# A four-layer attention / mixture-of-experts / linear-attention kernel on one core: who scales the gathered expert results, what order the linear stage takes, where the second layer's weights are split, and when the first large loads start

## The chip, the core and the metric

One NeuronCore of a Trainium2 chip runs the whole program. TensorE (PE) multiplies matrices, VectorE (DVE), ScalarE (ACT) and GpSimd (POOL) work on rows, and SyncE (SP) issues most of the DMAs. The metric is device time in microseconds (us); lower is better.

## The reference, cut to what matters

```python
x = layernorm(x + banded_attention(x))            # 16 heads, window of 32; inside: residual + projection
x = layernorm(x + experts_0(x))                   # 16 experts, top 4, exact gelu, biases
x = layernorm(x + linear_attention(x))            # out + alpha * (reads @ W_read.T), itself with a residual
x = layernorm(x + experts_1(x))                   # 8 experts, top 2, silu(g) * u, no biases

# the two steps that the change touches most:
fused = jnp.sum(w[..., None] * sel, axis=2)       # four expert results per token, each by its router weight
reads = ... tril-decayed (x x^T) (x W_write^T) ...# over 512 tokens of each of 8 batches
```

x has the shape (8, 512, 128) in float32. A token of a layer with experts goes to K0 = 4 (or K1 = 2) of them.

## The kernel before, in words

The token rows lie 128 to a partition tile, four tiles (T = 4) to each of the 8 batches (B). Everything that needs accuracy beyond bfloat16 is split in a high and a low bfloat16 part, weights too: ACT casts a chunk of 512 columns to the high part (`w_hi`), and POOL or DVE subtracts it from the raw chunk for the low part (`w_lo`). The raw chunks come one at a time into `w_raw`, which has two places. The first layer has 32 chunks, the second 24.

Five stages follow each other, each engine running its own program, with semaphores between them:

1. **Attention** over 8 batches of 5 windows (`body`). Beside it the 32 chunks of layer 0 are loaded and split, and each token's row is scattered by POOL into the regions of its experts (`paced_scatter`). Ahead of it SP issues the first loads (L433 to L469): four that the start waits for (`loaded_x`: the rows of batch 0, constants, gamma, beta), nine small ones (`loaded`), then five with the large ones (`loaded_later`: the rows of batches 1 to 7, a second part of the constants), then the masks. ACT issues four more (L1213 to L1216), the last of them `cb`, 736 KB.
2. **Experts of layer 0** (`expert_tiles(0)`), in tiles of 256 rows and groups of four tiles (`RING = 4`). PE does the outputs of tile j and then the hidden layer of tile j + 2; ACT does gelu and takes the outputs of PSUM into `ysb` (`take_out`); DVE splits the hidden values (L935, L936); POOL scatters the results by token (L705); SP loads row numbers and transposed rows.
3. **Linear attention** over 8 batches (`linear_body` on each engine), with the sum of the four gathered expert results ahead of it and the routing of layer 1 behind it. The steps of batch b in each engine's program order are
   - PE: reads of b (L1766), transposes of `x2w` of b + 1 (`turn_x2`, L1748) and of `x1f` of b (`turn_x1`, L1644), score block 0 of b + 1 (L1752), router logits of b (L1650), score blocks 1 to 3, values (L1757), ranks.
   - DVE: y3 and its statistics (L993, L763), `x2_apply(b + 1)` (L978), x1f (L1008), half of `combine(b + 2)` (L958, L963), one `decay_of` (L987), the router's choice, the second `decay_of`, weights, ranks and slots (`sidx`, L880), the last two `decay_of`, the other half of `combine`, `y_stats`.
   - ACT: the copies of x2 and x1 (L1375, L1392), the high part of the rows, two weight chunks, `spread`, `route`, `keep`, the copy of the values (L1379), the third weight chunk (L1386).
   - POOL: rstd3 (L658), the last three scatters of batch b - 1 (`FIRST = 5`), the low part of the rows (L646), three weight chunks (L664), five scatters of b (L639), rstd2 of b + 2 (L633).
   - SP: the gather of b + 2 (1 MB, L536), then raw weight chunks, each behind a wait for the low part of the chunk two before it.
4. **Experts of layer 1** (`expert_tiles(1)`), the same pattern, with PE waiting first for all 56 chunks.
5. **The last sums, the last layernorm and the stores.**

`combine` multiplies and adds in one DVE instruction for each of 16 pieces of 128 x 128, each on top of the one before:

```python
ins = dve.scalar_tensor_tensor(out=y[:, t, :], in0=gat0[:, par, t, k, :],
                               scalar=wsel[:, t, k:k + 1], in1=before, op0=ALU.mult, op1=ALU.add)
```

The order within each engine is written by hand; no planner orders it.

Of the kernel before, what the change touches and what calls it, by code (L numbers as in the profile page):

```python
# [52 lines left out]
CPB_1 = (CHUNKS - CHUNKS_0) // B  # L53
# [10 lines left out]
DVE_STEPS_1 = 20  # L64
# [17 lines left out]
TILES = max_tiles(E0, K0)  # L82
FIN = 4
# [34 lines left out]
def program(nc, x_in, w_all, wq_s, wk_s, wv_t, wo_t, gamma, beta, keys_t, rw_t, rb, b1, b2,  # L118
            w_write, w_read_t, decay, log_alpha, wr, const, const_b, out):
    ctx = ExitStack()  # L120
    with ctx:
# [8 lines left out]
        def sem(name):  # L130
# [135 lines left out]
        wsel = sb("wsel", [P, T, K0])  # L266
# [51 lines left out]
        (loaded_x, loaded, loaded_w, loaded_act, loaded_later, hi_done, lo_done, pool_step, dve_step, routes_ready, init_done, var_ready, rstd_ready, gated, gated_high,  # L318
# [3 lines left out]
         stored, keys_ready, wc_ready, gamma_ready, decay_ready, expd_ready,  # L322
         y2_ready, var3_ready, rstd3_ready, x2_ready, x2_turned, x2_copied, vv_ready, vv_copied,
         ws_ready, decayed, reads_ready, y3_ready, comb_done, out_ready, yf_ready, dlog_ready, x1_spread,
         to_init, masks_in, logits_taken) = [
            sem(n) for n in (
                "loaded_x loaded loaded_w loaded_act loaded_later hi_done lo_done pool_step dve_step routes_ready init_done var_ready rstd_ready gated gated_high "
# [3 lines left out]
                "stored keys_ready wc_ready gamma_ready decay_ready expd_ready "  # L331
                "y2_ready var3_ready rstd3_ready x2_ready x2_turned x2_copied vv_ready vv_copied "
                "ws_ready decayed reads_ready y3_ready comb_done out_ready yf_ready dlog_ready x1_spread "
# [19 lines left out]
        scaled = sem("scaled")  # L353
        scattered1 = pair_of("scattered1_")
# [77 lines left out]
        def _(sp):  # L432
# [3 lines left out]
            for dst, src in [(keys_sb[:, 0, :], keys_t), (keys_sb[:, 1, :], rw_t), (rb_sb[:, :], rb.to_broadcast([P, E0])),  # L436
# [33 lines left out]
            with sp.Fori(1, CHUNKS_0 // 2 + 1) as c:  # L470
# [14 lines left out]
            def expert_tiles(n):  # L485
# [28 lines left out]

                def group(g):
# [3 lines left out]
                    for u in range(RING):  # L519
# [5 lines left out]
                        load_rows(rows[u + (0 if first else RING)], u)  # L525

# [18 lines left out]
            for b in range(B):  # L545
# [3 lines left out]
                for c in range(CHUNKS_0 + CPB_1 * b + 2, min(CHUNKS_0 + CPB_1 * (b + 1) + 2, CHUNKS)):  # L549
                    sp.wait_ge(lo_done, c - 1)  # L550
# [190 lines left out]
        def _(dve):  # L741
# [248 lines left out]
            def linear_body(b, i, par, prev, nxt, nxt2):  # L990
# [7 lines left out]
                if nxt:  # L998
                    x2_apply(b + 1)
# [898 lines left out]
```

## Time and profile before

| | us |
|---|---|
| median of three runs | 1001.55 |
| lowest and highest | 998.93 and 1002.11 |
| the profiled execution | 1000.16 |
| its span, first to last instruction | 998.3 |
| busy in the span: PE / DVE / ACT / POOL | 733.8 / 654.9 / 488.2 / 545.2 |

### The profile page before, as it was taken

The numbers are of one execution on the slowest core, as the hardware profiler recorded it, in microseconds if no ns is written. First come the engines' busy times: TensorE is split into PE (matmuls) and PEld (weight loads), VectorE is DVE, ScalarE is ACT, GpSimd is POOL, SyncE is SP. The second block draws the span as 40 slices with busy tenths as digits, with TensorE's granted clock in tenths as the row PEclk, the third lists the DMA queues.
The fourth block names the chain that finished last, engine by engine and source line by source line (L and its number), as shares of the span: only waits on it lengthen the run. The fifth ranks groups of instructions, "written<-read, shape, count | busy, mean of one in ns | idle before, by whom it ended". The sixth has DMA issues, their size and how long they took to land.

```text
span 998.3 us, 34845 instructions
## 1 busy us (share of the span) xinstructions
PE 733.8 (74%) x11638; PEld 599.3 (60%) x11639; DVE 654.9 (66%) x1995; ACT 488.2 (49%) x1174; POOL 545.2 (55%) x562
## 2 busy tenths in 40 slices
PE   2789889789987109999999982656664189999900
PEld 0466566566666108899999881545543179899900
DVE  3456667577667407777777775777785367777756
ACT  1455557357555107666666650223322257777713
POOL 1022185486577755777776771377677624444433
PEclk9599999899999559999999995766676589999955
DMA  7011021121222233434444423233332233222253
GB/s 220 2 46 30 26 78 48 47 81 52 62 72 87 78 108 77 81 79 88 87 84 88 87 56 126 77 106 103 116 107 63 85 65 65 64 55 53 51 166 97
DMA packets 135794, 78.97 MB, mean 79 GB/s; under 512 B 104338, under 2 KB 116793, under 8 KB 135696
## 3 DMA queue, kind: packets, MB, share of 16 engines
q1 hardware_dynamic: 121808, 50.97, 20.9%
q0 software_dynamic: 13312, 25.31, 8.1%
q8 instruction: 66, 1.08, 0.5%
q10 hardware_dynamic: 576, 1.34, 0.4%
q14 instruction: 32, 0.26, 0.1%
HBM read 32.34 MB, written 32.63 MB: 65 GB/s over the span
## 4 chain that ended last, share of the span: by engine, by line
PE 62%; DVE 11%; POOL 9%; issue 8%; ACT 5%; DMA 3%; SPq 0%; POOLq 0%; DVEq 0%; ACTq 0%
PE avbank L1707 8%; PE proj L1707 7%; POOL xs L639 7%; PE avbank L1558 5%; PE s L1686 3%; PE s L1687 3%; PE s L1688 3%; PE t L1686 3%; PE t L1687 3%; PE t L1688 3%; PE t L1752 3%; PE t L1545 2%; PE s L1508 2%; PE proj L1464 2%; DVE nm L795 2%
## 5 line engine op out<-in xcount | busy, mean ns | idle before, releaser
L705 POOL DMA_INDIRECT yt<-ysb,to_now x224 | 231.7, 1035 | 160.5 <-ACT ysb L1335 87.4
L639 POOL DMA_INDIRECT xs<-x1p,sidx x192 | 189.0, 984 | 60.3 <-issue 48.0
L935 DVE CAST h_hi<-act_out 128x512 bf16<-128x512 f32 x152 | 71.1, 468 | 75.6 <-ACT act_out L1348 70.2
L1686 PE MATMUL s<-xt,w_hi 128*128 128x256 bf16 x296 | 81.8, 276 | 41.4 <-DMA xt<-xs 41.4
L936 DVE TENSOR_TENSOR h_lo<-act_out,h_hi 128x512 bf16<-128x512 f32 x152 | 106.4, 700 | 5.2
L1249 ACT ACTIVATE prob<-t 128x384 f32<-128x384 f32 (+1 forms) x160 | 73.2, 511 | 36.3 <-PE t L1545 36.0
L622 POOL TENSOR_TENSOR w_lo<-w_raw,w_hi 128x512 f32 (+1 forms) x28 | 32.5, 1160 | 106.8 <-ACT w_hi L1319 106.6
L1687 PE MATMUL s<-xt,w_hi 128*128 128x256 bf16 x296 | 81.9, 277 | 0.0
L1688 PE MATMUL s<-xt,w_lo 128*128 128x256 bf16 x296 | 81.9, 277 | 0.0
L1707 PE MATMUL avbank<-w_hi,h_hi 128*128 x448 | 81.0, 220 | 1.0 <-issue 0.6
L1686 PE MATMUL t<-xt,w_hi 128*128 128x256 bf16 x296 | 81.5, 275 | 0.0
L1687 PE MATMUL t<-xt,w_hi 128*128 128x256 bf16 x296 | 81.4, 275 | 0.0
L1688 PE MATMUL t<-xt,w_lo 128*128 128x256 bf16 x296 | 81.4, 275 | 0.0
L1707 PE MATMUL avbank<-w_lo,h_hi 128*128 x448 | 79.3, 219 | 0.0
L1707 PE MATMUL avbank<-w_hi,h_lo 128*128 x448 | 79.3, 219 | 0.0
L1707 PE MATMUL proj<-w_hi,h_hi 128*128 x448 | 78.3, 219 | 0.6 <-DVE h_lo L946 0.5
L1707 PE MATMUL proj<-w_hi,h_lo 128*128 x448 | 78.1, 219 | 0.0
L1707 PE MATMUL proj<-w_lo,h_hi 128*128 x448 | 78.1, 219 | 0.0
L1348 ACT ACTIVATE act_out<-s,b_sb 128x256 f32<-128x256 f32 x152 | 59.7, 475 | 16.1 <-PE s L1688 15.2
L1348 ACT ACTIVATE act_out<-t,b_sb 128x256 f32<-128x256 f32 x152 | 59.8, 475 | 13.1 <-PE t L1688 13.1
L1558 PE MATMUL avbank<-prob,vf 128*32 128x96 f32 (+1 forms) x1280 | 61.5, 266 | 1.8 <-issue 1.4
L815 DVE RECIPROCAL rden<-avbank 128x96 f32<-128x96 f32 (+1 forms) x40 | 31.8, 796 | 45.4 <-PE avbank L1558 45.4
(233 smaller groups left out, 2049.7 us busy)
## 6 DMA issues: line engine op xcount, KB each, us to landing
w_raw<-w_all SPq DMA_DIRECT2D x56, 256.0 KB
gat<-yt SPq DMA_DIRECT2D x8, 1024.0 KB, 6.0
gat<-yt SPq DMA_DIRECT2D x8, 512.0 KB, 4.2
yt<-ysb,to_now POOLq DMA_INDIRECT x224, 2.3
xs<-tail_rows SPq DMA_DIRECT2D x24, 129.0 KB, 2.2
xs<-x1p,sidx POOLq DMA_INDIRECT x192, 2.7
out<-ow SPq DMA_DIRECT2D x8, 256.0 KB, 2.3
xt<-xs SPq DMA_TRANSPOSE x112
```

The costliest lines, as they stand in the source:

```text
L622: pool.tensor_tensor(w0_lo[:, bass.ds(at, CH)], w_raw[:, w % 2, :], w0_hi[:, bass.ds(at, CH)], ALU.subtract).then_inc(lo_done, 1)
L639: pool.indirect_dma_start(out=xs[n][:, :], out_offset=bass.IndirectOffsetOnAxis(sidx[:, par, at:at + 1], 0), in_=x1p[:, par, t, k, :], in_ ...
L705: pool.indirect_dma_start(out=yt[n][:, :], out_offset=bass.IndirectOffsetOnAxis(to_now[:, u, s:s + 1], 0), in_=ysb[:, u, s, :], in_offset= ...
L935: ch.link(dve.tensor_copy(h_hi[:, par, c, :], act_out[:, par, c, :]))
L936: dve.tensor_tensor(h_lo[:, par, c, :], act_out[:, par, c, :], h_hi[:, par, c, :], ALU.subtract).then_inc(split_done[n], 1)
L1249: nc.scalar.activation(prob[:, g, 0:width], t_bank[g % 2][:, 0:width], ACT.Exp, scale=SCALE).then_inc(exp_done, 1)
L1348: ins = nc.scalar.activation(act_out[:, par, c, :], h_bank[2 * par + c // 2][:, (c % 2) * TILE:(c % 2 + 1) * TILE], ACT.Gelu, bias=b1_sb[: ...
L1558: ins = pe.matmul(dst[32 * t:32 * t + 32, 0:nq], value_block(par, w, t, g) if dst is num_ps else ones, prob[:, g, t * nq:(t + 1) * nq], st ...
L1686: pe.matmul(dst, w_h, xt[:, u, 0, :], start=True, stop=False)
L1687: pe.matmul(dst, w_h, xt[:, u, 1, :], start=False, stop=False)
L1688: return pe.matmul(dst, w_l, xt[:, u, 0, :], start=False, stop=True)
L1707: ins = pe.matmul(dst, x[:, par, c, rows], w, start=(n == 1 and c == 0 and m == 0 and k == 0), stop=True, skip_group_check=True)
```

## The change

- SP waits for `loaded_x` ahead of the large first loads. ACT issues `cb` only behind that wait, and does one Exp of a zeroed column first, once DVE has zeroed `vf`.
- In the experts stage of layer 0 each group g of four tiles also brings one chunk of the second layer's weights: SP loads it behind the group's rows, ACT casts it at the second tile (u = 1), DVE subtracts at the third (u = 2). 16 of 24 chunks are done there (a group past the sixteenth loads a chunk that the linear stage does again); 8 are left for the linear stage, one for each batch. Two chunks that SP used to load ahead at the end of attention are not.
- In the linear stage ACT multiplies the gathered results by their weights, in place (`scale_results`, 16 pieces of a batch, a whole batch ahead of their use), and DVE only adds (`pair_up` 128 x 1024 once, `add_up` 128 x 512 twice). The copy of the weights (`wsel`) goes.
- x1 comes before x2 on DVE, PE and ACT; the logits come before all score blocks; the sum of b + 2 is made in one piece, ahead of the router's choice; POOL sends three scatters of a batch at once and five in the next batch (`FIRST = 3`).

```diff
@@ SP @@
+            sp.wait_ge(loaded_x, 16 * LOADS_X)
             for dst, src in [(xres[:, T:NT, :], x_tiles[:, T:NT, :]), (wo[:, :], wo_t), (b1_sb[:, :], b1),
...
-            with sp.Fori(1, CHUNKS_0 // 2 + 1) as c:
+            with sp.Fori(1, CHUNKS_0 // 2) as c:
...
+                def load_weights(g):
+                    if not (type(g) is int and g == 0):
+                        sp.wait_ge(lo_beside, g)
+                        apart(sp)
+                    sp.dma_start(w_raw[:, 0, :], w_all[:, bass.ds(g * CH + CHUNKS_0 * CH, CH)]).then_inc(raw_in_beside, 16)
...
                         load_rows(rows[u + (0 if first else RING)], u)
+                    if n == 0:
+                        load_weights(g)
...
-                for c in range(CHUNKS_0 + CPB_1 * b + 2, min(CHUNKS_0 + CPB_1 * (b + 1) + 2, CHUNKS)):
-                    sp.wait_ge(lo_done, c - 1)
-                    sp.dma_start(w_raw[:, c % 2, :], w_all[:, c * CH:(c + 1) * CH]).then_inc(raw_in[c % 2], 16)
+                sp.wait_ge(lo_done, CHUNKS_0 + max(b - 1, 0))
+                c = CHUNKS_0 + GROUPS_0 + b
+                sp.dma_start(w_raw[:, b % 2, :], w_all[:, c * CH:(c + 1) * CH]).then_inc(raw_in[b % 2], 16)
@@ POOL, linear_body @@
-            FIRST = 5
+            FIRST = 3
...
-                for k in range(CPB_1):
-                    low_weights(b, i, par, k)
+                low_weights(b, par)
@@ DVE, expert_tiles(0) @@
+                            if u == 2:
+                                dve.wait_ge(hi_beside, g + 1)
+                                apart(dve)
+                                dve.tensor_tensor(w1_lo[:, bass.ds(g * CH, CH)], w_raw[:, 0, :],
+                                                  w1_hi[:, bass.ds(g * CH, CH)], ALU.subtract).then_inc(lo_beside, 1)
@@ DVE, in the place of combine @@
+            def add(dst, a, other):
+                return dve.scalar_tensor_tensor(out=dst, in0=a, scalar=1.0, in1=other, op0=ALU.mult, op1=ALU.add)
+
+            def pair_up(b, par):
+
+                dve.wait_ge(weighted_in, b + 1)
+                ch.link(add(gat0[:, par, :, 0:2, :], gat0[:, par, :, 0:2, :], gat0[:, par, :, 2:4, :]))
+
+            def add_up(b, par):
+                ch.link(add(y[:, :, :], gat0[:, par, :, 0, :], xres[:, bass.ds(b * T, T), :]))
+                add(y[:, :, :], gat0[:, par, :, 1, :], y[:, :, :]).then_inc(comb_done, 1)
+                dve.wait_ge(comb_done, b + 1)
@@ DVE, linear_body @@
-                if nxt:
-                    x2_apply(b + 1)
...
                 ins.then_inc(x1_ready, 1)
+                if nxt:
+                    x2_apply(b + 1)
                 if nxt2:
-                    combine(0, b + 2, i + 2, par, (0, 1))
-                if nxt:
-                    decay_of(b + 1, 0)
+                    pair_up(b + 2, par)
+                    add_up(b + 2, par)
                 take_logits(1, b)
                 choose(1)
                 mark(1)
                 if nxt:
+                    decay_of(b + 1, 0)
                     decay_of(b + 1, 1)
...
                 if nxt2:
-                    combine(0, b + 2, i + 2, par, (2, 3))
                     y_stats()
@@ ACT @@
-            for dst, src in [(wv[:, :], wv_t), (cb[:, :], const_b)]:
-                act.dma_start(dst, src).then_inc(loaded_act, 16)
+            act.dma_start(wv[:, :], wv_t).then_inc(loaded_act, 16)
+            act.wait_ge(v_zero, 1)
+            nc.scalar.activation(decay_m[:, 0:1], vf[:, 0, 0, 0, 0:1], ACT.Exp)
             act.wait_ge(loaded_x, 16 * LOADS_X)
+            act.dma_start(cb[:, :], const_b).then_inc(loaded_act, 16)
...
+                        if n == 0 and u == 1:
+                            act.wait_ge(raw_in_beside, 16 * g + 16)
+                            apart(act)
+                            nc.scalar.copy(w1_hi[:, bass.ds(g * CH, CH)], w_raw[:, 0, :]).then_inc(hi_beside, 1)
...
+            def scale_results(b, at, use):
+
+                act.wait_ge(gathered[0][at], 16 * use + 16)
+                for t in range(T):
+                    for k in range(K0):
+                        ins = nc.scalar.activation(gat0[:, at, t, k, :], gat0[:, at, t, k, :], ACT.Identity,
+                                                   scale=wres[:, bass.ds(b * T + t, 1), k:k + 1].rearrange("p a k -> p (a k)"))
+                ins.then_inc(weighted_in, 1)
...
-                if nxt:
-                    keep_x2_turned(b + 1)
                 act.wait_ge(x1_turned, B + b + 1)
                 nc.scalar.copy(x1_tl[:, :], xbank[:, :]).then_inc(x1_copied, 1)
+                if nxt:
+                    keep_x2_turned(b + 1)
                 high_rows(1, b, i, par)
-                for k in range(2):
-                    high_weights(k)
+                high_weights()
...
-                high_weights(2)
+                if nxt2 == 2:
+                    scale_results(b + 3, 1 - par, i + 2 if par else i + 1)
...
             act.wait_ge(init_done, 2)
+            scale_results(0, 0, 0)
+            scale_results(1, 1, 0)
             keep_x2_turned(0)
             keep_values(0)
-            over_batches(act, linear_body)
+            scale_results(2, 0, 1)
@@ PE, linear_body @@
-                if nxt:
-                    turn_x2(b + 1)
                 pe.wait_ge(rank_used[1], b)
                 turn_x1(1, b, xbank)
                 if nxt:
+                    turn_x2(b + 1)
+                logits(1, b, rt_lg)
+                if nxt:
                     pe.wait_ge(x2_copied, b + 2)
                     write_scores(b + 1, 0)
-                logits(1, b, rt_lg)
```

## Rows read from the trace of the kernel before

**Rows 1.** Busy by stage: PE, PEld, DVE, ACT, POOL, then granted clock, DMA share, GB/s.
```profile
366.00:603.00 237.00, 220.97 (x2888) 201.66 (x2888) 170.83 (x306) 148.90 (x381) 162.18 (x156) 0.97 0.38 79
626.00:795.00 169.00, 92.89 (x437) 72.40 (x435) 118.88 (x575) 46.73 (x106) 113.34 (x110) 0.66 0.30 96
```

**Rows 2.** The chain that ended last, at the start: start, us, what.
```profile
2.24 7.03 DMA gb<-beta
14.49 1.28 ACT L1221
```

**Rows 3.** DMA issues at the start: count, KB each, median us from issue to landing.
```profile
cb<-const_b ACTq DMA_DIRECT2D x1, 736.0 KB, 6.9
wqs<-wq_s ACTq DMA_DIRECT2D x1, 256.0 KB, 3.1
```

**Rows 4.** DVE, in order of time, at the start: where it first needs a later load.
```profile
24.60 0.85 DVE L763 BATCH_NORM_STATS2 stat<-xres 128x6 f32<-128x128 f32 x4
```

**Rows 5.** DVE's first cast of the layer-0 experts: busy, mean ns, idle before.
```profile
L935 DVE CAST h_hi<-act_out 128x512 bf16<-128x512 f32 x152 | 71.1, 468 | 75.6 <-ACT act_out L1348 70.2 <-issue 5.4
```

**Rows 6.** Two tiles of that stage in order of time, ACT, DVE, PE.
```profile
473.49 1.57 ACT L1348 ACTIVATE act_out<-s,b_sb 128x256 f32<-128x256 f32 x4 [0.30 <-PE s L1688]
...
477.12 0.43 DVE L935 CAST h_hi<-act_out 128x512 bf16<-128x512 f32 x1 [0.55 <-ACT act_out L1348]
478.65 0.69 DVE L936 TENSOR_TENSOR h_lo<-act_out,h_hi 128x512 bf16<-128x512 f32 x1
...
479.48 0.22 PE L1707 MATMUL proj<-w_hi,h_hi 128*128 x1
```

**Rows 7.** PE in the linear stage: reads of batches 0, 1 and 3, transposes behind.
```profile
625.19 2.49 PE L1766 MATMUL proj<-vv,pm 128*128 128x128 f32 x20 [0.76 <-ACT vv L1379]
...
641.85 2.79 PE L1766 MATMUL proj<-vv,pm 128*128 128x128 f32 x20 [0.64 <-ACT vv L1379]
...
683.11 2.82 PE L1766 MATMUL proj<-vv,pm 128*128 128x128 f32 x20 [0.64 <-ACT vv L1379]
693.39 1.12 PE L1748 MATMUL proj<-cf,x2w 128*128 128x128 f32 x4 [7.46 <-DVE x2w L978]
```

**Rows 8.** The same batch 3, POOL.
```profile
683.69 1.16 POOL L664 TENSOR_TENSOR w_lo<-w_raw,w_hi 128x512 f32 x1 [3.99 <-ACT w_hi L1386]
...
691.14 1.04 POOL L633 TENSOR_TENSOR rstd<-ve,cf 128x4 f32<-128x4 f32 x1
692.17 1.00 POOL L658 TENSOR_TENSOR rstd<-ve,cf 128x4 f32<-128x4 f32 x1
```

**Rows 9.** The same batch 3, DVE.
```profile
683.52 0.17 DVE L880 CAST sidx<-slf 128x8 uint32<-128x8 f32 x1
...
688.53 0.68 DVE L993 SCALAR_TENSOR_TENSOR y<-x2w,proj 128x512 f32<-128x512 f32 x1
...
690.63 0.17 DVE L769 TENSOR_SCALAR ve<-mv 128x4 f32<-128x4 f32 x1
...
693.33 1.11 DVE L1008 TENSOR_SCALAR x1f<-y,mv,rstd 128x128 f32<-128x128 f32 x4
```

**Rows 10.** ACT: its pause in batch 3, and two prices of four 128 x 128 pieces.
```profile
694.54 0.59 ACT L1375 COPY x_t<-proj 128x512 f32<-128x512 f32 x1 [11.05 <-PE proj L1748]
...
698.26 0.90 ACT L1262 COPY x1p<-x1p 128x128 f32<-128x128 f32 x4 [0.47 <-POOL x1p L646]
...
964.87 1.65 ACT L1441 ACTIVATE ow<-yf,shift,rstd 128x128 f32<-128x128 f32 x4 [14.73 <-POOL shift L696]
```

**Rows 11.** DVE in the first sum of the linear stage (12 of its 16 pieces).
```profile
609.25 3.49 DVE L963 SCALAR_TENSOR_TENSOR y<-gat,wsel,y 128x128 f32<-128x128 f32 x12
```

**Rows 12.** The last batch: PE's reads, and DVE's wait for rstd3.
```profile
765.15 2.87 PE L1766 MATMUL proj<-vv,pm 128*128 128x128 f32 x20 [0.56 <-ACT vv L1379]
...
774.14 1.28 DVE L1008 TENSOR_SCALAR x1f<-y,mv,rstd 128x128 f32<-128x128 f32 x4 [3.65 <-POOL rstd L658]
```

**Rows 13.** The granted clock behind the reads of batch 3.
```profile
688.00:690.00 2.00, 0.00 (x0) 0.00 (x0) 1.90 (x10) 0.00 (x0) 1.56 (x2) 0.68 1.04 403
```

More of the change, by code:

```diff
@@ L52 @@
 CPB_0 = CHUNKS_0 // B
-CPB_1 = (CHUNKS - CHUNKS_0) // B
 XW = 2 * D + 2
@@ L82 @@
 TILES = max_tiles(E0, K0)
+GROUPS_0 = B * L * K0 // (RING * TILE)
+assert CHUNKS - CHUNKS_0 - GROUPS_0 == B and TILES // RING <= CHUNKS - CHUNKS_0
 FIN = 4
@@ L315, in program @@
         yt = [nc.dram_tensor(f"yt{n}", [B * L * top[n], D], F32).ap() for n in range(2)]
-        (loaded_x, loaded, loaded_w, loaded_act, loaded_later, hi_done, lo_done, pool_step, dve_step, routes_ready, init_done, var_ready, rstd_ready, gated, gated_high,
+        (loaded_x, loaded, loaded_w, loaded_act, loaded_later, hi_done, lo_done, dve_step, routes_ready, init_done, var_ready, rstd_ready, gated, gated_high,
          xhat_ready, xhat_turned, xn_ready, proj_ready, half_ready, halves_split, built, stack_even, stack_odd, spread_ready, w_once_ready, v_ready, v_copied,
@@ L353, in program @@
         scaled = sem("scaled")
+        weighted_in = sem("weighted_in")
+        raw_in_beside, hi_beside, lo_beside = sem("raw_in_beside"), sem("hi_beside"), sem("lo_beside")
         scattered1 = pair_of("scattered1_")
@@ L952, in expert_tiles @@
                 apart(dve)
-            def combine(n, b, count, par, ks):
-                k_n = top[n]
-                if 0 in ks:
-                    ch.link(dve.tensor_copy(wsel[:, :, :], wres[:, bass.ds(b * T, T), 0:k_n]))
-                    dve.wait_ge(gathered[n][par], 16 * count)
-                for k in ks:
-                    for t in range(T):
-                        before = xres[:, b * T + t, :] if k == 0 else y[:, t, :]
-                        ins = dve.scalar_tensor_tensor(out=y[:, t, :], in0=gat0[:, par, t, k, :],
-                                                       scalar=wsel[:, t, k:k + 1], in1=before,
-                                                       op0=ALU.mult, op1=ALU.add)
-                    if k < k_n - 1:
-                        ch.link(ins)
-                    else:
-                        ins.then_inc(comb_done, 1)
-                        dve.wait_ge(comb_done, B * n + b + 1)
+            def add(dst, a, other):
[7 more added lines that the diff above has]
+                dve.wait_ge(comb_done, b + 1)
             def y_stats():
@@ L1196, in _ @@
             dve.wait_ge(x1_kept, B)
-            combine(0, 0, 1, 0, range(K0))
+            pair_up(0, 0)
+            add_up(0, 0)
             y_stats()
             x2_apply(0)
-            combine(0, 1, 1, 1, range(K0))
+            pair_up(1, 1)
+            add_up(1, 1)
             y_stats()
@@ L1381, in linear_body, with high_weights @@
             def linear_body(b, i, par, nxt, nxt2):
[L1383 to L1387 removed]
+                def high_weights():
+                    act.wait_ge(raw_in[par], 16 * (CHUNKS_0 // 2 + i + 1))
+                    nc.scalar.copy(w1_hi[:, bass.ds((GROUPS_0 + b) * CH, CH)], w_raw[:, par, :]).then_inc(hi_done, 1)
+                act.wait_ge(x1_turned, B + b + 1)
+                nc.scalar.copy(x1_tl[:, :], xbank[:, :]).then_inc(x1_copied, 1)
                 if nxt:
                     keep_x2_turned(b + 1)
[L1391 to L1392 removed]
                 high_rows(1, b, i, par)
[L1394 to L1395 removed]
+                high_weights()
                 spread(1, b, par)
@@ L1431, in _ @@
             act.wait_ge(init_done, 2)
+            scale_results(0, 0, 0)
+            scale_results(1, 1, 0)
             keep_x2_turned(0)
             keep_values(0)
-            over_batches(act, linear_body)
+            scale_results(2, 0, 1)
+            with act.Fori(0, B // 2 - 2) as i:
+                linear_body(2 * i, i, 0, True, 2)
+                linear_body(2 * i + 1, i, 1, True, 2)
+            linear_body(B - 4, B // 2 - 2, 0, True, 2)
+            linear_body(B - 3, B // 2 - 2, 1, True, True)
+            linear_body(B - 2, B // 2 - 1, 0, True, False)
+            linear_body(B - 1, B // 2 - 1, 1, False, False)
             expert_tiles(1)
```

35 lines of the change are left out of this document (13 added, 22 removed).

## The prediction

> **What bounds the kernel now.** I read the busy times by stage first. In the layer-0 experts PE works 221.0 of 237 us; in the linear stage it works 92.9 of 169, DVE 118.9, POOL 113.3, ACT 46.7 [rows 1]. So the first is PE's, and work put beside it on DVE and ACT is free as long as PE does not wait; the second belongs to no engine but to a loop of waits, and what counts there is the length of that loop.
>
> Then I read one batch of that stage on each engine. Its reads start at 683.11, those of batch 1 at 641.85 and of batch 7 at 765.15: (765.15 - 641.85) / 6 = 20.55 us a batch [rows 7, 12]. The loop is this. DVE has the slots at 683.69 [rows 9]. POOL, which had idled 3.99 us for ACT's third weight chunk, subtracts that chunk, until 684.85, then sends five scatters until 691.14, 1.26 us each, then takes rstd2 and rstd3, until 693.17 [rows 8]. All the while DVE's variance for rstd3 had been there since 690.80 [rows 9]. PE idles 7.46 us, until x2 comes at 693.39 [rows 7]; transposes, scores, logits and values follow and free the next reads. POOL's queue, with weight work and scatters in it, is what ends last.
>
> In the start the chain runs through the landing of beta (issued 2.24, 7.03 us) and an activation table load of 1.28 us at ACT's first activation [rows 2].
>
> **The change, part by part.** The sum goes against the profiled execution, 1000.16 us (998.3 of span and 1.9 around it), which lies 1.4 under the median of the three runs.
>
> *Start.* The Exp at ACT's head has its table loaded while the rows are still under way, so 1.28 us leave the chain [rows 2]; ACT has nothing else to do then. `cb` (736 KB) was issued at 2.14 and landed 6.9 us later, at the same 9 us as beta [rows 3]. Without it ahead, beta lands sooner. At the least nothing is gained; at the most beta takes the 3.1 us in which `wqs` (256 KB), issued ahead of `cb`, landed [rows 3], 3.9 less. I take 2.2, just nearer the second, since by bytes `cb` is some 40% of what is loaded by then (256 + 92 + 512 + 64 KB and the small ones are the rest). The SP wait holds the later loads until beta has landed, about the 7.3 us at which they were issued anyway, and with them the masks and the first `w_raw` loads. DVE needs the first later load at 24.60, then at about 21 [rows 4]; the last of the five was issued at 13.8, so with 4 to 5 us of landing there are some 2 us of margin. Sum: -3.5 (0 to -5.2).
>
> *Experts of layer 0.* 76 tiles are 19 groups. Each adds one ACT cast (0.62 us), one DVE subtraction of 128 x 512 (0.69), one SP load and two small waits. DVE idles 75.6 us before its first casts alone, 4.0 a group, against 0.69 plus a wait [rows 5]. Locally: the cast goes in ahead of the gelu that started at 473.49 after 0.30 us of idle, so that this gelu starts 0.3 late; the DVE subtraction pushes the following split from 477.12 by about 0.5. That split ends at 479.34, and PE, which starts on the tile's first half at 479.48, needs the second half 0.67 later, at about 480.15: 0.8 of slack against 0.5 [rows 6]. The load has from the subtraction in one group to ACT's cast in the next, over two tiles or about 7 us; 256 KB landed in 3.1 at the crowded start [rows 3]. Behind the waiting SP stand the numbers and rows of tiles that are not due for two tiles more. So PE waits hardly: +1 us for the stage, bounds 0 and 19 x 0.5 = +9.5. The two chunks no longer loaded ahead at the end of attention had nobody waiting for them: 0.
>
> *First sum of the linear stage.* Here ACT's scaling is on the path, for DVE can do nothing before it. No row has an activation with one pointer operand. Four pieces cost 0.90 as a plain copy and 1.65 with scale and bias pointers [rows 10]: 16 cost 3.6 to 6.6. I take the middle, 4.7, for one pointer is half of two. DVE then adds, 128 x 1024 at about 1.2 and 128 x 512 twice at 0.68 [rows 9], 2.7 with the links. Before, 16 pieces took 4.7 (12 in 3.49) [rows 11]. So +2.7 (+1.6 to +4.6). The second batch's scaling ends before x2 is turned.
> The Trainium skill (ScalarE: Activation LUTs, Rules for kernel authors) says to put a multiplication on VectorE and not on ScalarE. By that rule the products belong where they were; a piece costs 0.29 on DVE [rows 11] against my 0.29 on ACT and up to 0.41, so row and rule agree that ACT is no faster. The rule asks where a piece is cheaper; the rows of the steady batches below ask which engine waits, and there ACT does.
>
> *Steady batch, times from the start of its reads.* Slots at 0.58 [rows 9]. The third weight subtraction (1.16) and two of the five scatters (2 x 1.26) are out of the way, so three scatters run from about 0.8 to 4.6 [rows 8]. rstd2 5.65, rstd3 6.65 [rows 8]. The other bound: reads 2.82, y3 and statistics 2.27 (688.53 to 690.80), rstd3 1.0 plus hand-overs, 6.25 [rows 7, 9]. POOL is later by 0.4. x1f 1.11 more, 7.85 [rows 9]; PE turns x1, and x2 behind it (DVE makes x2 meanwhile), 1.1 each: 10.05. From the end of the two transposes to the next reads it took 683.11 + 20.55 - (693.39 + 2.22) = 8.05; the same matmuls now run in another order, and ACT's copies of x1 and x2 (0.59 each) are done when asked for. So the period is 18.1 against 20.55, -2.45, six times: -14.7.
> What was free must stay so. DVE adds until 11.75 and logits are there at 11.6; choice 2.2, two decays 1.2, weights 1.1 end at 16.4, before the ranks at 17.5. POOL's five scatters, low rows and the one weight chunk end at 15.5, before the slots at 18.7. ACT scales from 18.7 for 4.7 us in a pause that was 11.05 [rows 10] and is then about 8; with the table load of every second batch it is done by 24.8, and it is asked for at 27. At 6.6 us of scaling it would be 26.7, still in time.
> *First period.* It had no scatters and took 16.66 (625.19 to 641.85) [rows 7]. x1 now goes ahead of x2, which puts x2's transpose behind rstd3: 4.8 for the variance, 1.1, 1.2, 2.2 and 8.05 are 17.4: +0.75.
> *Last batch.* x1f started 8.99 after the reads [rows 12]; now three scatters and no rstd2, so 6.2: -2.8. Five old scatters behind it (6.4), low rows and one chunk end by 15, before the slots, so the final eight scatters start as before.
> Linear stage: +2.7 - 14.7 + 0.75 - 2.8 = -14.0.
>
> Sum: -3.5 + 1 - 14.0 = -16.5, so 983.7 for the profiled execution, and 985.0 for the median.
>
> **Rivals.**
> *The experts stage gives some back.* Each group's extra work reaches PE, 0.3 to 0.5 us of wait, 6 to 9.5 us in all: 991 to 994. For it: only 0.3 us of the slack is left [rows 6], and a split that happens to be slow eats it. Against it: DVE's 4.0 us of idle a group. Chance 0.15.
> *The loop is held by something else.* The DVE program is 0.4 us or less from the path in two places (the sum at the logits, the statistics at the next reads). If a batch takes 19.3, the stage gains 7 less: 992. Chance 0.15.
> *The clock stays up.* Behind the reads the clock fell from 2.4 to 1.2 GHz within the stretch 688 to 690, some 2.8 us after PE's last matmul [rows 13], and PE turned and scored at 1.2 until late in the block. PE now idles 5.0 us and not 7.5, still longer than 2.8, so I count 1.2 GHz. If it often stays up, the scores shrink, and the path is DVE's own: slots to rstd3 5.9, x1 and x2 2.3, sum 2.7, choice to slots 6: 16.9 a batch, 7 us less in all: 978. The Trainium skill (TensorE: Matmul & The Clock Gate, HAM oscillation) has the clock fall behind an idle stretch and rise only under sustained work; that the fall comes sometimes and not always at 5 us is not shown by any row here. Chance 0.15.
> *Slower.* The raw chunk of a group is late. Its place: SP issues it behind the wait for the last group's subtraction, ACT stops at u = 1 until it is there, and gelu of the next tile stands behind it. It decides if a chunk takes over 7 us plus the 0.8 of slack. At 9 us a group loses 1.2 us; 19 groups lose 23, more than all that is won: 1007. For it: DMA engines are 38% busy there, with transposes in the same queue [rows 1]. Against: 3.1 us at the start with the engines fuller. Chance 0.05.
> *It does not do what it says at the start:* beta lands at 9.3 all the same, or the table is loaded again. Then 987 to 988. Chance 0.1.
> The forecast itself (a sum within about 4 us of 985) has 0.4.
>
> **How the numbers follow.** About 0.3%, 3 us, is what a measurement of this kernel can tell from no change. The time is that of the likeliest case, 985. The range 975 to 994 holds the forecast and the first, second, third and fifth rival in their main parts, and the bounds of start (0 to -5.2) and scaling. Faster by over 3 us: all but the slow rival and a joint failure of stages, 0.91; within 3 us 0.03, slower 0.06.
>
> **What would show it.** Right: reads 18.1 us apart; POOL with three scatters between slots and rstd2 and no wait for w_hi behind them; x1f at 6.7 from the reads; 16 ACT pieces of about 0.29 in the pause, none waited for by DVE but the first; groups of 11.6 us in the experts stage; loaded_x near 7 us and the table load ahead of it. Wrong: PE waiting for h_lo or h_hi in the experts; ACT waiting for `w_raw`; DVE waiting for ACT in `pair_up`; the clock at 1.00 during the scores of most batches.

## The result, and the profile after

The changed kernel takes 995.82 us (median of 5 runs, 994.34 to 996.57), the kernel before beside it 1001.55 (997.25 to 1002.11): a ratio of 0.9951, with an interval of 0.9932 to 0.997. It is faster, by 5.7 us between the medians and 4.9 by the ratio, where 16.5 were forecast, and its time lies above the range. The profiled execution took 995.82 with a span of 994.0.

Both traces were cut at the same landmarks (first expert tile, last product of the experts, start of each batch's reads, first tile of the second experts):

| stretch | before | after | difference | forecast |
|---|---|---|---|---|
| to the first tile of the layer-0 experts | 372.67 | 370.93 | -1.74 | -3.5 |
| those experts | 224.11 | 224.92 | +0.81 | +1 |
| from them to the first reads | 28.41 | 31.49 | +3.08 | +2.7 |
| first period | 16.66 | 17.27 | +0.61 | +0.75 |
| six steady periods | 123.30 | 116.81 | -6.49 | -14.7 |
| last reads to the first tile of layer 1 | 36.40 | 35.51 | -0.89 | -2.8 |
| all else | | | +0.32 | 0 |
| span | 998.3 | 994.0 | -4.3 | -16.5 |

Four terms are near their forecast. Two, both in the linear stage, are short by 10.1 us together, and the start by 1.8.

By stage, these lines answer to [rows 1] (same columns; the second window is moved by 2 us with the stage):

```profile
366.00:603.00 237.00, 219.82 (x2888) 200.96 (x2888) 174.80 (x324) 156.51 (x400) 162.41 (x155) 0.98 0.45 100
628.00:797.00 169.00, 93.21 (x439) 72.92 (x438) 116.97 (x491) 65.15 (x183) 98.64 (x94) 0.68 0.21 67
```

DVE, ACT and POOL took on the work as planned: ACT has 18 us more in the linear stage, POOL 15 less. DVE, whose sum of a batch fell from 16 pieces (4.7 us by [rows 11]) to three additions (2.6), some 12 us over six batches, has only 1.9 us less. That is the first hint: something on DVE became longer.

The start, DMA on the chain that ended last, and ACT, both against [rows 2]:

```profile
2.23 4.43 DMA gb<-beta
```

```profile
2.25 1.28 ACT L1228 ACT_TABLE_LOAD   x1 [2.12 <-issue]
```

Beta lands 2.6 us sooner (2.2 forecast) and the table load is off the chain.

The work put beside the experts, by line (count, lowest, median and highest ns), and then PE's waits over the whole execution, by group (L946 is the split of the layer-0 experts, L961 that of layer 1):

```profile
L1384 ACT CAST w_hi<-w_raw x19: 621/621/622, 378.3 to 588.4; 128x512 f32 x17, 128x512 bf16<-128x512 f32 x2
```

```profile
L951 DVE TENSOR_TENSOR w_lo<-w_raw,w_hi x19: 677/684/686, 381.9 to 591.9; 128x512 f32 x18, 128x512 bf16<-128x512 f32 x1
```

```profile
L1740 PE MATMUL avbank<-w_hi,h_hi 128*128 x448 | 81.0, 220 | 2.0 <-DVE h_lo L946 0.9 <-issue 0.6
L1740 PE MATMUL proj<-w_hi,h_hi 128*128 x448 | 78.3, 219 | 0.7 <-DVE h_lo L961 0.5 <-DVE h_lo L946 0.2
```

19 casts and 19 subtractions, 25 us of work, made PE wait 1.1 us for DVE's split (L946, 0.9 and 0.2); before, PE waited for none there. ACT's 16 scaled pieces took 4.79 us in this steady batch (4.7 forecast):

```profile
702.22 4.79 ACT L1395 ACTIVATE gat<-gat,wres 128x128 f32<-128x128 f32 x16
```

Now one steady batch, the one whose reads start at 702.45. DVE from x1f to the mask, in order of time:

```profile
711.18 1.12 DVE L1016 TENSOR_SCALAR x1f<-y,mv,rstd 128x128 f32<-128x128 f32 x4 [1.09 <-POOL rstd L671]
...
716.34 0.19 DVE L834 COPY lg<-xbank 128x32 f32<-128x32 f32 x1 [0.28 <-PE xbank L1683]
...
717.89 2.59 DVE L848 TENSOR_TENSOR dtop<-mx 128x8 f32<-128x8 f32 x1
720.40 0.16 DVE L850 CAST idf<-ix 128x8 f32<-128x8 uint32 x1
720.60 0.23 DVE L856 TENSOR_TENSOR oneh<-cf,idf 128x64 f32<-128x64 f32 x1
```

and POOL beside it:

```profile
715.61 1.28 POOL L652 DMA_INDIRECT xs<-x1p,sidx  x1 [0.30 <-issue]
717.20 0.96 POOL L652 DMA_INDIRECT xs<-x1p,sidx  x1 [0.30 <-issue]
718.18 1.16 POOL L659 TENSOR_TENSOR x1p<-x1f,x1p 128x512 bf16<-128x512 f32 x1
719.29 1.15 POOL L675 TENSOR_TENSOR w_lo<-w_raw,w_hi 128x512 f32 x1
```

A subtraction of eight numbers a partition (`dtop`, the top logits less the largest, in `choose`) takes 2.59 us. It ends at 720.48; POOL's second subtraction ends at 720.44. In the trace of before the same instruction, in the batch of [rows 9], took 0.17. It started at 700.31 and met only the last 0.13 us of POOL's subtractions, which ended at 700.44:

```profile
700.11 0.16 DVE L836 FIND_INDEX8 ix<-mx,lg 128x8 uint32<-128x8 f32 x1
700.31 0.17 DVE L838 TENSOR_TENSOR dtop<-mx 128x8 f32<-128x8 f32 x1
```

```profile
697.04 1.18 POOL L646 TENSOR_TENSOR x1p<-x1f,x1p 128x512 bf16<-128x512 f32 x1
698.16 2.28 POOL L664 TENSOR_TENSOR w_lo<-w_raw,w_hi 128x512 f32 x2
```

In one batch of before, the last, it came earlier against POOL and took 0.66 (780.70 to 781.36; POOL's subtractions ended at 781.32). So the trace that the prediction was made from held one instance already:

```profile
L838 DVE TENSOR_TENSOR dtop<-mx x7: 168/169/659, 659.2 to 780.7; 128x8 f32<-128x8 f32 x7
```

The eight batches together, after, by line (lowest, median and highest ns):

```profile
L848 DVE TENSOR_TENSOR dtop<-mx x8: 474/2487/2691, 639.7 to 775.4; 128x8 f32<-128x8 f32 x8
```

What is behind it on DVE comes late: mask, weights, slots, the last two decays. PE's reads (against [rows 7], which had 20 matmuls in one piece) now stop after six for a decay:

```profile
702.45 0.93 PE L1799 MATMUL proj<-vv,pm 128*128 128x128 f32 x6 [0.64 <-ACT vv L1405]
704.48 3.17 PE L1799 MATMUL proj<-vv,pm 128*128 128x128 f32 x14 [1.10 <-DVE pm L997]
```

The 14 matmuls behind the stop take 3.17 us here, against 1.83 in two other steady batches. The granted clock fell to 0.50 (1.2 GHz) just as PE went on:

```profile
705.00:708.00 3.00, 2.65 (x13) 2.35 (x12) 1.26 (x9) 2.01 (x7) 2.39 (x3) 0.50 0.13 44
```

In three of the six steady batches the second part is long in this way (3.17, 2.95 and 2.50). What decides whether the clock falls there was not tried.

My theory for the experiments: two POOL subtractions hold this DVE instruction; the moved scatters (three ahead of rstd3, five behind) have brought the two together. Without the hold, the forecast of the loop stands. Rivals: dtop is long for what precedes it on DVE; or it is only POOL's queue or the clock that lengthens the loop.

### The profile page after: what moved, and what is told of

It reads as the page before. It is cut to its first block, busy times and chain, and to the rows that moved or that the text cites. A ratio compares the mean times of both kernels' runs of the same rounds, so it can differ in the third digit from the quotient of the medians.

```text
span 994.0 us, 35010 instructions
## 1 busy us (share of the span) xinstructions
PE 735.6 (74%) x11638; PEld 600.4 (60%) x11639; DVE 653.0 (66%) x1902; ACT 523.7 (53%) x1305; POOL 530.4 (53%) x546
## 3 DMA queue, kind: packets, MB, share of 16 engines
q10 hardware_dynamic: 576, 1.34, 0.4%
## 4 chain that ended last, share of the span: by engine, by line
PE 57%; DVE 16%; issue 10%; POOL 7%; ACT 5%; DMA 3%; DVEq 0%; SPq 0%; POOLq 0%; ACTq 0%
PE avbank L1740 8%; PE proj L1740 7%; POOL xs L652 5%; PE avbank L1591 5%; PE s L1719 3%; PE s L1720 3%; PE s L1721 3%; PE t L1719 3%; PE t L1720 3%; PE t L1721 3%; PE t L1578 2%; PE s L1541 2%; PE proj L1497 2%; DVE nm L805 2%; DVE yf L1048 2%
## 5 line engine op out<-in xcount | busy, mean ns | idle before, releaser
L652 POOL DMA_INDIRECT xs<-x1p,sidx x192 | 191.3, 996 | 95.9 <-issue 46.3
L945 DVE CAST h_hi<-act_out 128x512 bf16<-128x512 f32 x152 | 65.2, 429 | 72.0 <-ACT act_out L1361 65.2
L946 DVE TENSOR_TENSOR h_lo<-act_out,h_hi 128x512 bf16<-128x512 f32 x152 | 105.4, 694 | 5.2
```

What stands on the lines that cost most here:

```text
L652: pool.indirect_dma_start(out=xs[n][:, :], out_offset=bass.IndirectOffsetOnAxis(sidx[:, par, at:at + 1], 0), in_=x1p[:, par, t, k, :], in_ ...
L945: ch.link(dve.tensor_copy(h_hi[:, par, c, :], act_out[:, par, c, :]))
L946: dve.tensor_tensor(h_lo[:, par, c, :], act_out[:, par, c, :], h_hi[:, par, c, :], ALU.subtract).then_inc(split_done[n], 1)
```

## The experiments

**The start alone.** The kernel before with only the start's part of the change (the SP wait, `cb` behind the first rows, the early Exp).

```diff
+            sp.wait_ge(loaded_x, 16 * LOADS_X)
             for dst, src in [(xres[:, T:NT, :], x_tiles[:, T:NT, :]), (wo[:, :], wo_t), (b1_sb[:, :], b1),
...
+            act.wait_ge(v_zero, 1)
+            nc.scalar.activation(decay_m[:, 0:1], vf[:, 0, 0, 0, 0:1], ACT.Exp)
             act.wait_ge(loaded_x, 16 * LOADS_X)
+            act.dma_start(cb[:, :], const_b).then_inc(loaded_act, 16)
```

> The kernel before with the change's start alone (later loads and cb behind the first rows, Exp first). In the changed kernel the first work of DVE on later rows came 3.7 us sooner (20.9 instead of 24.6), but the first expert tile only 1.7 us sooner. Theory 'the lead is lost inside attention': the start shows 3.7 us, the first expert tile 1 to 3 us, and the time falls by 1 to 3 us. Rival 'the lead is kept, and the other parts of the change took it back': first expert tile and time 3.5 to 4 us sooner.

Measured: 999.25 us against 1001.96, ratio 0.9969 (0.9954 to 0.9984). The ratio is 3.1 us; the first expert tile starts at 369.49, 3.18 sooner than before. That lies between what the two theories wanted (1 to 3 us, or 3.5 to 4), so this run alone decides for neither. The linear stage is as it was (steady periods 20.48 to 20.70). So the term of the start, -3.5, was near; the changed kernel's own profile had lost part of it by the experts.

**POOL's two subtractions behind the mask.** In the changed kernel, POOL waits for the mask (which comes behind `dtop` and `oneh`) before low rows and low weights, and ACT's exponential of `dtop` goes ahead of its spread of the low rows, since that now waits for POOL. Nothing is taken away, but two things move: POOL's subtractions, and ACT's order. The next run moves one of POOL's subtractions alone.

```diff
@@ ACT, linear_body @@
-                spread(1, b, par)
                 route(1, b)
+                spread(1, b, par)
@@ POOL, linear_body @@
+                pool.wait_ge(mask_ready[1], b + 1)
                 low_rows(1, b, par)
                 low_weights(b, par)
```

> The changed kernel, with POOL's two subtractions of 128 x 512 in each linear batch (low rows, low weights) held back until DVE has made the mask, and ACT's route ahead of its spread. Theory 'lock': DVE's small subtraction for the softmax (128 x 8, two SBUF inputs) lasted 2.59 us instead of 0.17 because POOL's subtractions ran; with them late it lasts 0.2, each of the seven periods is 1.0 to 2.0 us shorter (17.5 to 18.6 instead of 19.5), and the kernel 6 to 12 us faster than the changed one (984 to 990). Rival 'POOL's scatters and their wake-up of 0.8 us set the period': the subtraction is short, but the periods stay at 19 to 20 and the time at 994 to 996, since POOL had 4 us of idle there. Rival 'the reordered PE block is longer': the same.

Measured: 987.33 us (983.8 to 987.73), ratio to before 0.9843 (0.982 to 0.9867). It beats both kernels with one wait more than the changed one. DVE and POOL in the same place of a batch:

```profile
713.50 0.17 DVE L849 TENSOR_TENSOR dtop<-mx 128x8 f32<-128x8 f32 x1
...
716.00 0.72 DVE L878 TENSOR_SCALAR rsum<-rsum 128x4 f32<-128x4 f32 x1
```

```profile
714.43 1.15 POOL L659 TENSOR_TENSOR x1p<-x1f,x1p 128x512 bf16<-128x512 f32 x1 [0.66 <-DVE mask L860]
715.54 1.16 POOL L675 TENSOR_TENSOR w_lo<-w_raw,w_hi 128x512 f32 x1
```

`dtop` is at 0.17, the steady periods 17.72 to 18.85, mean 18.2 (18.1 forecast for the change), and from the last reads to layer 1 it takes 33.66, 2.7 less than before (2.8 forecast). One small hold is left: `rsum` ends at 716.72, POOL at 716.70; it took 0.30 to 0.76 us over the eight batches, where the changed kernel had 0.17.

**Only the weights behind the mask.** Low rows stay where they were.

```diff
                 low_rows(1, b, par)
+                pool.wait_ge(mask_ready[1], b + 1)
                 low_weights(b, par)
```

> The changed kernel with only the low weights' subtraction held back until the mask; low rows stay. Lock: the DVE subtraction lasts 1.2 to 1.5 us instead of 2.59 (one POOL operation of 1.16 less), periods 0.5 to 1.2 shorter, time 989 to 993. Rivals: periods and time as in the changed kernel.

Measured: 987.6 us (985.66 to 989.6), ratio 0.9863 (0.9837 to 0.9889).

```profile
712.02 1.48 DVE L849 TENSOR_TENSOR dtop<-mx 128x8 f32<-128x8 f32 x1
```

```profile
712.30 1.17 POOL L659 TENSOR_TENSOR x1p<-x1f,x1p 128x512 bf16<-128x512 f32 x1
714.38 1.16 POOL L675 TENSOR_TENSOR w_lo<-w_raw,w_hi 128x512 f32 x1 [0.91 <-DVE mask L860]
```

With one POOL subtraction beside it, `dtop` lasts up to the end of that one (713.50 and 713.47). This run changes nothing but one wait on POOL, so its gain over the changed kernel (8.2 us between the medians) is not owed to ACT's order. The time is below the 989 to 993 that I expected: half the hold costs hardly more than none, 0.3 us between the medians of the two kernels and 2 by their ratios, whose intervals overlap. The steady periods are 18.7 in the mean (17.78 to 19.57), against 18.2.

**The weights' subtraction twice.** POOL does the same subtraction two times, one behind the other.

```diff
+        twice = expd_ready
...
             def low_weights(b, par):
                 pool.wait_ge(hi_done, CHUNKS_0 + b + 1)
+                pool.tensor_tensor(w1_lo[:, bass.ds((GROUPS_0 + b) * CH, CH)], w_raw[:, par, :],
+                                   w1_hi[:, bass.ds((GROUPS_0 + b) * CH, CH)], ALU.subtract).then_inc(twice, 1)
+                pool.wait_ge(twice, b + 2)
+                apart(pool)
                 pool.tensor_tensor(w1_lo[:, bass.ds((GROUPS_0 + b) * CH, CH)], w_raw[:, par, :],
```

> The changed kernel with the low weights' subtraction done twice by POOL (the second overwrites the first with the same values). POOL idles some 4 us behind it before the slots come, so by POOL's own queue the second costs nothing. Lock: 1.16 us more of blocked DVE time in each batch, on the same small subtraction or on the next operation with two SBUF inputs, and 1 us more per batch, +5 to +9 in all: 1001 to 1005. Rivals: 995 to 997.

Measured: 998.77 us (996.75 to 1002.63), ratio 0.9973 (0.9959 to 0.9987), 2 to 3 above the changed kernel, with intervals that overlap, and below the 1001 to 1005 expected. The profiled execution is the slowest of the ten (1002.63). DVE in two batches:

```profile
659.24 2.58 DVE L853 TENSOR_TENSOR dtop<-mx 128x8 f32<-128x8 f32 x1
661.94 1.23 DVE L861 TENSOR_TENSOR oneh<-cf,idf 128x64 f32<-128x64 f32 x1
679.93 2.39 DVE L853 TENSOR_TENSOR dtop<-mx 128x8 f32<-128x8 f32 x1
682.44 0.23 DVE L861 TENSOR_TENSOR oneh<-cf,idf 128x64 f32<-128x64 f32 x1
```

`dtop` did not grow, for it slips through between POOL's second and third subtraction (0.15 us apart). The third then holds `oneh`, the next DVE operation with two inputs from SBUF, in three batches (1.23 us), and misses it in the others. I had expected 1 us more in every batch; in place of that each POOL instruction holds only what comes up beside it.

**The changed kernel again**, unaltered, beside the last three kernels.

> The changed kernel, unaltered, on the chip and beside the kernels of this batch. In its first profile the lead that the start gives (3.96 us at the first attention batch) was down to 1.20 at the eighth, while the start alone kept 3.2 us of it up to the first expert tile (369.49 against 372.67). Theory: the start is worth the same in both, and what was lost inside attention belongs to that execution. Then the ratio is again 0.995 (0.993 to 0.997), the median 994 to 997, and the first expert tile of this profile starts anywhere from 369 to 372.7. Rival: the changed kernel loses the lead for a reason of its own (the transfers that now wait for the first rows). Then its first expert tile starts at 370.9 or later again and the leads fall in the same attention batches. By either theory the subtraction of the router's choice (dtop) lasts 2.4 to 2.7 us in the linear batches, and six steady periods sum to about 117 us.

Measured: 997.01 us (991.2 to 998.74, 12 runs) against 1001.09, ratio 0.9948 (0.9932 to 0.9965): the result repeats, and `dtop` with it (2.40 to 2.69 in five batches). The six steady periods take 119.02 in this profile, where some 117 were expected: two executions of one kernel differ by 2.2 us there. The first expert tile starts at 371.39, so the rival (a lead lost for the kernel's own reason) was not excluded by this run. The kernel with only the weights behind the mask has the same start and attention code, and its first tile starts at 368.87; the question comes back at the end of this section.

**Five scatters first.** The changed kernel with `FIRST = 5`, as before had it. No wait is added; only POOL's placement differs.

```diff
-            FIRST = 3
+            FIRST = 5
```

> The changed kernel with five of a batch's eight scatters ahead of the next batch's rstd, as the kernel before had, instead of three. Nothing waits for the mask. Theory of the shared port: the hold depends only on where POOL's two subtractions fall. Five scatters from the slots (0.98 us to wake, 1.27 each, to 7.3 us after sidx) and then two rstds (2.05) put x1f at 9.5 us after sidx, where it was 7.3; the three scatters that remain end about 4 us after x1f starts, and low rows and low weights run 4.0 to 6.3 us after it, ahead of the subtraction of the choice at 6.7: dtop lasts 0.17 (up to 0.5 where they slip). From x1f to sidx then takes 11.3 us (12.9 in the changed kernel), and a period 9.5 + 11.4 = 20.9 us instead of 19.5 (mean of six): some 1002 us, now by POOL's queue. Rival: dtop is long for what it follows on DVE (the chain of the large sums ahead of it), not for POOL. Then it lasts 2.4 us or more here too, and a period takes 22 us or more: over 1008 us.

Measured: 1002.04 us (one run), steady periods 20.34 to 20.73. DVE by line, then POOL ahead of x1f:

```profile
L848 DVE TENSOR_TENSOR dtop<-mx x8: 167/396/483, 640.0 to 783.1; 128x8 f32<-128x8 f32 x8
```

```profile
713.15 0.96 POOL L652 DMA_INDIRECT xs<-x1p,sidx  x1 [0.30 <-issue]
714.14 1.04 POOL L646 TENSOR_TENSOR rstd<-ve,cf 128x4 f32<-128x4 f32 x1
715.17 1.00 POOL L671 TENSOR_TENSOR rstd<-ve,cf 128x4 f32<-128x4 f32 x1
```

The hold is down to at most 0.48 us by placement alone, so the 2.4 us do not come from what precedes `dtop` on DVE; what is left of it ends with POOL's low weights too (702.60 and 702.58 in one batch). And the loop is back at the 20.5 us of the kernel before, now held by POOL's queue ahead of rstd3. Moving scatters behind rstd3 is what makes the loop shorter, as forecast, and it moved the subtractions onto the choice in the same stroke.

**y3 first.** The version with both subtractions late, and in addition POOL takes rstd3 ahead of rstd2, and ACT copies the next values ahead of the spread.

```diff
@@ ACT, linear_body @@
+                if nxt:
+                    keep_values(b + 1)
                 spread(1, b, par)
                 keep(b)
-                if nxt:
-                    keep_values(b + 1)
@@ POOL, linear_body @@
                 rstd_of_y3(b)
+                if prev and nxt:
+                    rstd_of_y(B + b + 2)
                 if prev:
...
                 send_of(par, range(FIRST if nxt else T * K1))
-                if nxt2:
-                    rstd_of_y(B + b + 3)
```

> The version with both POOL subtractions behind the mask (987.33 us), with two more moves: POOL takes the rstd of y3 ahead of that of the next y (which now stands behind it, before the five scatters), and ScalarE copies the next batch's values ahead of the spread and the copy of x1. In that version's trace the rstd of y3 starts at 705.66, when the other one (704.63, 1.04 us) is through, though its ve was ready at 705.0: 0.5 to 0.6 us later than it need be, in each of seven batches. Theory: x1f, and with it the period, comes 0.5 to 0.6 us sooner, and the rstd of y (1.0 us) ends beside the four x1f operations (1.12), so that x2w waits 0.1 at most: periods of 17.6 instead of 18.2 and 983.5 us (981.5 to 985.5). Rival: the reads of the next batch (the late decays, the copy of the values) hold the loop, so that x1f earlier buys nothing, or x2w late takes it back: 986 to 989 us.

Measured: 983.68 us (982.18 to 987.7), ratio to before 0.9834 (0.9806 to 0.9861); the lowest median of the study, though its interval overlaps that of the version it builds on. Steady periods 17.23 to 17.47, and one of 19.28. DVE in one batch, and POOL:

```profile
709.36 0.17 DVE L849 TENSOR_TENSOR dtop<-mx 128x8 f32<-128x8 f32 x1
...
712.05 1.39 DVE L878 TENSOR_SCALAR rsum<-rsum 128x4 f32<-128x4 f32 x1
```

```profile
701.69 1.04 POOL L671 TENSOR_TENSOR rstd<-ve,cf 128x4 f32<-128x4 f32 x1 [0.43 <-DVE ve L780]
702.72 1.03 POOL L646 TENSOR_TENSOR rstd<-ve,cf 128x4 f32<-128x4 f32 x1
...
708.88 0.96 POOL L652 DMA_INDIRECT xs<-x1p,sidx  x1 [0.30 <-issue]
...
712.24 1.17 POOL L675 TENSOR_TENSOR w_lo<-w_raw,w_hi 128x512 f32 x1
```

rstd3 now waits for DVE's variance and not for rstd2. The five scatters run 1 us later against the batch, the subtractions behind them, and so the hold of `rsum` has grown to 1.39. The next reads after this `rsum` waited for ACT's copy of the values, so that it costs little there; in four other batches they stopped 0.17 to 1.38 us for the last decays, which stand behind `rsum`. The stop of 1.38 is at the head of the period of 19.28, right behind a `rsum` of 1.39. What of these stops the hold made was not tried.

**The choice's subtraction by a scalar.** The changed kernel with `dtop` written as four operations, each with one tensor and one scalar from SBUF.

```diff
-                dve.tensor_tensor(dtop[:, :, 0:k_n], mx8[:, :, 0:k_n], mx8[:, :, 0:1].to_broadcast([P, T, k_n]),
-                                  ALU.subtract).then_inc(d_ready[n], 1)
+                for t in range(T):
+                    ins = dve.tensor_scalar(dtop[:, t, 0:k_n], mx8[:, t, 0:k_n], mx8[:, t, 0:1], None, ALU.subtract)
+                ins.then_inc(d_ready[n], 1)
```

> The changed kernel with the router's subtraction (one DVE operation with two inputs from SBUF, 2.4 to 2.7 us in the linear batches) written as four, each with one input from SBUF and a scalar from SBUF (128x2 of one row block). It asks which forms POOL's subtractions hold. Theory A: only a DVE operation with two tensors from SBUF is held. Then the four last 0.1 us each and the next one with two tensors (oneh, 128x64) lasts 1.9 us or so instead of 0.23. Theory B: an operation with a scalar and one fp32 tensor from SBUF is held too (in the version with both subtractions late the product rsum, 128x4, lasted 0.72 us up to the end of POOL's low weights). Then the first of the four lasts 2.3 us or more and oneh stays at 0.23. The time is the same by both, 995 to 999 us: the hold is moved, not removed.

Measured: 995.9 us (one run). By line, and the two behind it in one batch:

```profile
L849 DVE TENSOR_SCALAR dtop<-mx x28: 214/217/2712, 655.9 to 776.8; 128x2 f32<-128x2 f32 x28
```

```profile
715.73 3.08 DVE L849 TENSOR_SCALAR dtop<-mx 128x2 f32<-128x2 f32 x4
718.72 0.16 DVE L851 CAST idf<-ix 128x8 f32<-128x8 uint32 x1
718.92 0.22 DVE L857 TENSOR_TENSOR oneh<-cf,idf 128x64 f32<-128x64 f32 x1
```

In each of these seven batches one of the four takes long, up to 2.71, and the others 0.21, and `oneh` is at 0.22: theory B. The form with one tensor and a scalar is held as well, as the `rsum` rows had hinted.

The first expert tile in this execution starts at 368.95. The choice of layer 0 uses the changed lines too, so its attention code is not quite that of the changed kernel. But the changed kernel and five of its variants (all but this one) have the same code up to the linear stage, and their first expert tiles start anywhere from 368.87 to 372.56. So the 370.93 of its own profile is no property of the code. I set the granted clock of the stretch 12 to 51 us beside it, for every execution with the new start:

| execution | granted clock 12 to 51 | first expert tile |
|---|---|---|
| weights late | 0.69 | 368.87 |
| choice by a scalar | 0.69 | 368.95 |
| weights twice | 0.69 | 372.56 |
| start alone | 0.77 | 369.49 |
| y3 first | 0.78 | 370.23 |
| both late | 0.87 | 372.27 |
| after | 1.00 | 370.93 |
| after again | 1.00 | 371.39 |
| five first | 1.00 | 371.65 |

The three executions at 0.69 include the earliest first tile and the latest. So this clock does not decide how much of the lead is left, and what does stays open.

## Why the prediction was wrong

**The step that failed** is in the paragraph on the steady batch: "What was free must stay so. DVE adds until 11.75 and logits are there at 11.6; choice 2.2 ... POOL's five scatters, low rows and the one weight chunk end at 15.5". By these very times the choice ran from about 12 to 14 and POOL's two subtractions from 13.2 to 15.5, one beside the other. I checked that each would end before it was asked for, and never whether the two could run at once. Each engine was priced alone. In the batch shown `dtop` took 2.59 instead of 0.17.

What that hold is worth: with it gone, the six steady periods take 109.29 us (14.0 less than before; 14.7 forecast) and the last stretch 33.66 (2.7 less; 2.8 forecast). With it they take 116.81 and 35.51. So 9.4 of the 10.1 us that the two terms lack came back in a version that takes no work away. That version also moves ACT's route ahead of its spread; with the one wait on POOL alone, and half the hold left, 6.6 came back (112.01 and 33.73). All these are single profiles, and the repeat of the changed kernel took 119.02 and 34.64, so the sizes are good to some 2 us. The version with both late takes 987.33 where 985.0 was forecast for the change.

A hold of 2.4 us costs a period 1.25 us (109.29 and 116.81 over six; 1.6 by the repeat), not 2.4. The reads start by ACT's copy of the values, not by DVE, and part of the lateness of mask and slots falls into waits that were there. Part of the price is not DVE's time at all but the slower second half of the reads, 1.34 us in the batch shown, since the clock fell behind PE's stop.

**The rest of the sum.** *Start*, -3.5: the part alone gives 3.1 by the ratio; right. In the changed kernel's profile 1.7 were left by the first expert tile, in others with the same code 0.1 to 3.8. *Experts*, +1: +0.81; right, and so was the cover named for it (DVE's idle time before its casts). *First sum*, +2.7: +3.08, with ACT's first 32 pieces in 9.45, 4.7 for 16 as forecast. *First period*, +0.75: +0.61. *Last batch*, -2.8: three scatters and no rstd2 came true. But the late decays made y3 start 3.83 after the reads instead of 2.91 and x1f 7.28 instead of 6.2; behind it `dtop` took 1.91, and -0.9 was left.

```profile
768.70 1.28 DVE L1016 TENSOR_SCALAR x1f<-y,mv,rstd 128x128 f32<-128x128 f32 x4 [1.08 <-POOL rstd L671]
...
775.42 1.91 DVE L848 TENSOR_TENSOR dtop<-mx 128x8 f32<-128x8 f32 x1
```

**Also missing, and smaller.** POOL needs 0.8 us from DVE's slots to its first scatter when it has been idle (sidx ends at 704.07, the scatter starts at 704.88); before, a weight subtraction started there at 683.69, just as the slots came, and the scatters followed it without a wait [rows 8, 9]. And scatters are longer beside DVE's additions: 1.47 beside the 128 x 1024 one and 1.28 beside those of 128 x 512, where 0.96 is usual.

**The rivals.** "The loop is held by something else", chance 0.15, with 19.3 us a batch and 992, is the nearest: the mean batch took 19.5. It named DVE's program as the tight place, rightly, but for a length it could not have found by adding durations. With the start's loss in this execution the time was above even that case. The experts did not give back, no chunk was late, and the clock did not stay up in a way that shows in time: the mean granted clock of the stage is 0.68 (0.66 before, [rows 1]). The range should have held a case in which two engines exclude each other; it had none.

The Trainium skill (SBUF — State Buffer, SBUF: two separate sides) says that a DVE operation with two SBUF inputs, or in a 2-port mode, and a GpSimd operation that reads SBUF exclude each other for a whole instruction, the one that starts first going ahead. On the exclusion the runs here agree: 0.17 alone, 1.48 beside one POOL subtraction of 1.17, 2.59 beside two. On who goes ahead the recorded starts do not bear it out: `dtop` is recorded at 717.89, POOL's subtraction at 718.18, and `dtop` was held all the same. The maxima and index searches that ran beside POOL's subtractions in the kernel before kept their 0.16 to 0.37 us.

## What to carry to other kernels

When work moves between queues, lay DVE's and POOL's new programs side by side in time and look at what meets. A small DVE operation that reads two tensors, or a tensor and a scalar, from SBUF lasted here until the POOL subtraction that it met was through, and all that stands behind it on DVE waited too. One added wait, which keeps one of POOL's two large subtractions off the router's choice, was worth more (8.2 us between the medians) than the whole change had brought (5.7). Before a queue is lightened, ask what stood in it that kept two such operations apart.

## What was not expected of the hardware

- A DVE instruction of 0.17 us took 2.39 to 2.69 us in five of eight batches of the changed kernel and 2.07 and 1.91 in two more, each time up to the end of POOL's last subtraction, within 0.04 us; the hold applies to two tensors from SBUF and to a tensor and a scalar from SBUF alike.
- The held instruction's recorded start lies up to 0.4 us ahead of POOL's subtraction (717.89 and 718.18; 715.73 and 716.11), while a scatter ran. A scatter alone did not hold it: 0.17 at 709.36 beside one from 708.88 to 709.84. (The cast right behind it took 0.37 there instead of 0.16, up to 709.81; that was not followed up.) Whether the record of a start is early, or POOL takes its operands before its row begins, stays open.
- The hold is not always there: two POOL subtractions 0.15 us apart let one DVE operation through between them, and whether the next is caught changes from batch to batch (1.23 and 0.23 us).
- Beta, 0.5 KB, landed 4.4 us after its issue, and 7.0 with the 736 KB of `cb` issued just ahead of it.
